# Gated cross-attention and top-2 expert block on one core: where and when the query projection runs

## What was changed

The query's projection is taken out of `misc_ps` and goes to `q_ps`, columns 312 to 439 of the first bank of the scores. It is issued last of the three projections instead of first, behind a wait for the exponentials of the first softmax half of the sequence before (which read that bank), and tells its readers by a semaphore of its own, `query_ps`. On VectorE the additions that make x and the logits stand ahead of the low half of the query instead of behind it, and they wait for `proj_ps`, which now comes with the logits' matmul and starts to count at step 3. No arithmetic is added or removed.

```diff
--- before.py
+++ after.py
@@ -221,6 +221,7 @@
         av_ps = ps("av_ps", [T, 512])
         misc_ps = ps("misc_ps", [128, 512])
         turned_rows = pair_ps[:, 1, T:4 * T]
+        q_ps = s_ps[:, 0, CH * LK:CH * LK + T]
         count_ps = s_ps[:, 2, CH * LK + 8:CH * LK + 8 + (XB + 1) * E]
         last_count_ps = av_ps[:, 0:(XB + 1) * E]
         table_ps = [misc_ps[0:1, 2 * T + 16:2 * T + 16 + 2 * TILES], av_ps[0:1, T:T + 2 * TILES]]
@@ -251,6 +252,7 @@
         turn_ps = sem("turn_ps")
         turn_sb = sem("turn_sb")
         proj_ps = sem("proj_ps")
+        query_ps = sem("query_ps")
         qh_done = sem("qh_done")
         q_done = sem("q_done")
         s_done = sem("s_done")
@@ -804,9 +806,9 @@
                     at(act, back_ps, k - 2)
                     nc.scalar.activation(oT[:, :], av_ps[:, 0:2 * T], ACT.Copy).then_inc(sums_sb, 1)
                 if has(k, 0):
-                    act.wait_ge(proj_ps, k + 1)
+                    act.wait_ge(query_ps, k + 1)
                     at(act, s_done, 2 * k - 2)
-                    nc.scalar.activation(qst[:, u % 2, 0, :], misc_ps[:, 0:T], ACT.Identity,
+                    nc.scalar.activation(qst[:, u % 2, 0, :], q_ps, ACT.Identity,
                                          bias=bq_col[:, 0:1]).then_inc(qh_done, 1)
                 if has(k, 1):
                     exponentials(1)
@@ -1145,25 +1147,25 @@
                     maxima(1)
                 if has_group(k, u):
                     routing_mid(group(u, turn))
-                if has(k, 0):
-                    dve.wait_ge(qh_done, k + 1)
-                    nc.vector.scalar_tensor_tensor(out=qst[:, u % 2, 1, :], in0=misc_ps[:, 0:T], scalar=bq_col[:, 0:1],
-                                                   in1=qst[:, u % 2, 0, :].bitcast(F32), op0=ALU.add,
-                                                   op1=ALU.subtract).then_inc(q_done, 1)
                 if has(k, 3):
                     b = k - 3
-                    dve.wait_ge(proj_ps, k + 1)
+                    dve.wait_ge(proj_ps, k - 2)
                     dve.wait_ge(xbo_done, b + 1)
                     nc.vector.tensor_tensor(xs[:, b, :], misc_ps[:, T:2 * T], xs[:, b, :], ALU.add).then_inc(x2_done, 1)
                 if has(k, 5):
                     b = k - 5
-                    dve.wait_ge(proj_ps, k + 1)
+                    dve.wait_ge(proj_ps, k - 2)
                     if isinstance(b, int) and b == 0:
                         dve.wait_ge(wg_in, 32)
                     if has_group(k, u) and u == 5:
                         dve.wait_ge(route, group(u, turn) * ROUTE + 2)
                     nc.vector.tensor_tensor(logits[:, (u - 5) % XB, :], misc_ps[:, 2 * T:2 * T + E], bg_rows[:, :],
                                             ALU.add).then_inc(logit_done, 1)
+                if has(k, 0):
+                    dve.wait_ge(qh_done, k + 1)
+                    nc.vector.scalar_tensor_tensor(out=qst[:, u % 2, 1, :], in0=q_ps, scalar=bq_col[:, 0:1],
+                                                   in1=qst[:, u % 2, 0, :].bitcast(F32), op0=ALU.add,
+                                                   op1=ALU.subtract).then_inc(q_done, 1)
                 if k == TURN_TABLE:
 
                     nc.vector.tensor_copy(tile_table[:, 0, :, :], table_ps[0].rearrange("p (a n) -> p a n", a=2)
@@ -1511,10 +1513,6 @@
                     pe.wait_ge(turn_sb, k + 1)
                     if isinstance(k, int) and k == TURN_TABLE + 1:
                         pe.wait_ge(table_done, 1)
-                    if has(k, 0):
-                        if isinstance(k, int) and k == 0:
-                            pe.wait_ge(q_weights_in, 32)
-                        last = nc.tensor.matmul(misc_ps[:, 0:T], wq[:, :], tT[:, 0:T], start=True, stop=True)
                     if has(k, 3):
                         last = nc.tensor.matmul(misc_ps[:, T:2 * T], tT[:, T:2 * T], wo[:, :], start=True, stop=True)
                     if has(k, 5):
@@ -1524,7 +1522,15 @@
                                                 start=True, stop=True)
                     if isinstance(k, int) and k == TURN_TABLE:
                         last = turn_table(0)
-                    last.then_inc(proj_ps, 1)
+                    if has(k, 3) or has(k, 5):
+                        last.then_inc(proj_ps, 1)
+                    if has(k, 0):
+                        if isinstance(k, int) and k == 0:
+                            pe.wait_ge(q_weights_in, 32)
+                        if has(k, 1):
+                            pe.wait_ge(exp_done, 2 * k - 1)
+                        nc.tensor.matmul(q_ps, wq[:, :], tT[:, 0:T], start=True, stop=True,
+                                         skip_group_check=True).then_inc(query_ps, 1)
                 if has(k, 1):
                     less_maxima(1)
                 if has(k, 2):
```

## The program it belongs to

```python
x = x + tanh(g_xattn) * attention(layernorm(x), ctx, ctx, Wq, bq, Wk, bk, Wv, bv, Wo, bo)
x = x + tanh(g_ffn) * experts(layernorm(x), Wg, bg, W1, b1, W2, b2)

def attention(q, k, v, ...):
    qh, kh, vh = heads(q @ Wq + bq), heads(k @ Wk + bk), heads(v @ Wv + bv)
    return concat(softmax(qh @ kh.T / sqrt(8)) @ vh) @ Wo + bo

def experts(x, ...):
    gate = softmax(x @ Wg + bg)          # 8 experts
    w, idx = top_k(gate, 2); w = w / sum(w)
    return sum over the two of w * (gelu(x @ W1[e] + b1[e]) @ W2[e] + b2[e])
```

## The kernel as it stood

| quantity | value |
|---|---|
| median of 3 runs | 671.08 us (670.66 to 672.06) |
| the profiled execution: own time / span | 670.22 us / 668.5 us |
| granted TensorE clock, mean | 0.991 |
| busy: TensorE matmul / weight load | 630.0 us (94%) / 548.4 us (82%) |
| busy: VectorE / ScalarE / GpSimd | 508.6 (76%) / 463.5 (69%) / 443.2 us (66%) |
| chain that ended last | PE 80%, DVE 9%, issue 5%, ACT 3% |

### One profiled run, no edit

One profiled execution on the slowest core, in us unless ns is written; L12 is line 12 of the kernel. 1 busy time (PEld: TensorE's weight loads), 2 busy tenths in 40 slices (PEclk: granted clock), 3 DMA queues, 4 the chain that ended last, 5 costly groups with the idle time before them and its releaser, 6 DMA issues.

```text
span 668.5 us, 20740 instructions
## 1 busy us (share of the span) xinstructions
PE 630.0 (94%) x6044; PEld 548.4 (82%) x6044; DVE 508.6 (76%) x1845; ACT 463.5 (69%) x1235; POOL 443.2 (66%) x572
## 2 busy tenths in 40 slices
PE   3999999999999999999999979999999999999991
PEld 1777877777878788778777768999999999999991
DVE  5577778889887788888788766777766666678876
ACT  2566677777777777777777766766455555588887
POOL 6444334467777777777777777777777777566663
PEclk9999999999999999999999998999999999999997
DMA  4121561172352322222112412345333223356787
GB/s 112 21 56 28 152 175 23 26 189 49 43 117 38 76 51 51 68 43 46 38 38 47 98 56 65 92 110 124 89 93 90 81 89 91 90 180 176 201 270 226
DMA packets 104505, 61.96 MB, mean 93 GB/s; under 512 B 57698, under 2 KB 93924, under 8 KB 104420
## 3 DMA queue, kind: packets, MB, share of 16 engines
q1 hardware_dynamic: 95200, 42.96, 27.7%
q0 software_dynamic: 8768, 17.86, 8.0%
q10 hardware_dynamic: 452, 0.15, 0.1%
HBM read 30.33 MB, written 24.07 MB: 81 GB/s over the span
## 4 chain that ended last, share of the span: by engine, by line
PE 80%; DVE 9%; issue 5%; ACT 3%; DVEq 1%; POOL 0%; ACTq 0%; POOLq 0%
PE pair_ps L1588 16%; PE pair_ps L1435 8%; PE av_ps L1452 7%; PE s_ps L1425 5%; PE s_ps L1402 5%; PE s_ps L1572 4%; PE s_ps L1574 4%; PE s_ps L1573 4%; PE misc_ps L1517 4%; PE av_ps L1449 4%; PE pair_ps L1495 3%; PE misc_ps L1478 3%; PE misc_ps L1519 2%; PE misc_ps L1555 2%; PE misc_ps L1472 2%
## 5 line engine op out<-in xcount | busy, mean ns | idle before, releaser
L707 POOL DMA_INDIRECT expert_out<-late,row_now x142 | 148.5, 1046 | 57.6 <-issue 37.7
L863 ACT ACTIVATE late<-s_ps,late 128x256 f32<-128x256 f32 x284 | 111.2, 475 | 59.4 <-PE s_ps L1574 58.0
L685 POOL DMA_INDIRECT routed<-soon x128 | 129.5, 1012 | 33.6 <-issue 32.0
L1588 PE MATMUL pair_ps<-late 128*128 128x128 f32 x1136 | 139.0, 276 | 0.3 <-ACT late L863 0.3
L1588 PEld LDWEIGHTS pair_ps<-late 128*128 128x128 f32 x1136 | 133.6, 193 | 0.5 <-ACT late L863 0.5
L654 POOL TENSOR_TENSOR rstd<-mean_var,half_power 128x2 f32<-128x2 f32 (+1 forms) x69 | 49.5, 717 | 108.4 <-DVE mean_var L1117 108.1
L968 DVE TENSOR_REDUCE mx<-s_ps 128x8 fp32r<-128x616 f32 x128 | 102.2, 798 | 10.3 <-PE s_ps L1402 8.4
L763 ACT ACTIVATE soon<-pair_ps 128x512 f32<-128x512 f32 x128 | 76.4, 597 | 38.7 <-PE pair_ps L1435 37.0
L1572 PE MATMUL s_ps<-km 128*128 128x256 f32 x284 | 86.2, 303 | 0.0
L1435 PE MATMUL pair_ps<-ident,soon 128*128 128x128 f32 x512 | 80.8, 281 | 0.7 <-ACT soon L763 0.7
L1573 PE MATMUL s_ps<-km 128*128 128x256 f32 x284 | 80.6, 284 | 0.0
(11 more groups left out here) (205 smaller groups left out, 1481.2 us busy)
## 6 DMA issues: line engine op xcount, KB each, us to landing
late<-routed SPq DMA_DIRECT2D x71, 129.0 KB
soon<-expert_out SPq DMA_DIRECT2D x16, 512.0 KB, 4.8
km<-kst SPq DMA_DIRECT2D x248, 19.2 KB
xs<-in_x SPq DMA_DIRECT2D x8, 512.0 KB, 5.0
arena<-in_L_ffn_W SPq DMA_DIRECT2D x2, 2048.0 KB, 9.0
out_x<-xs SPq DMA_DIRECT2D x16, 256.0 KB
expert_out<-late,row_now POOLq DMA_INDIRECT x142
soon<-v_rows SPq DMA_DIRECT2D x128, 3.2 KB
```

The lines of the kernel that those rows point to most:

```text
L685: nc.gpsimd.indirect_dma_start(out=routed, out_offset=bass.IndirectOffsetOnAxis(ap=nrow[:, d, c, D + 1:D + 2].bitcast(I32), axis=0), in_=n ...
L707: nc.gpsimd.indirect_dma_start(out=expert_out, out_offset=bass.IndirectOffsetOnAxis(ap=row_now[:, u, s_:s_ + 1], axis=0), in_=yb[:, u, s_, ...
L863: nc.scalar.activation(hT[:, v, c, :], st_ps[:, v, c // 2, (c % 2) * TILE:(c % 2 + 1) * TILE], ACT.Gelu_apprx_tanh, bias=wbuf[:, v, O_B1 + ...
L1588: last = nc.tensor.matmul(pair_ps[:, u % 2, s_ * D:(s_ + 1) * D], hT[:, u % 2, c, s_ * 128:(s_ + 1) * 128], wbuf[:, u % 2, O_W2 + c * D:O_ ...
```

## Forecast, written ahead of the run

TensorE was taken to bound the attention pipeline, at about 5.8 us a step. Some 0.15 us net per step over about 60 steps, 9 us, with the expert stage untouched, gave 662 us, range 655 to 672.

## Measured

Run time went down by 1.7%.

The kernel after takes 659.83 us (median, 657.96 to 662.53) against 671.0 us before: ratio 0.983, 95% interval 0.980 to 0.986, 11.2 us less. (The ratios in this document are those on record; they are not the quotients of the two medians and can differ from them by up to 0.003.) Measured again on another chip the ratio was 0.984 (0.981 to 0.987). The profiled execution took 662.53 us, span 660.8 us against 668.5 us, at a mean granted clock of 0.983 against 0.991.

What follows compares the result with a forecast made beforehand.

Steps and rivals of the forecast that it cites:

- This step of the forecast: TensorE before the keys' or values' projection: with x and logits in front, a wait of 0.2 to 0.3 us goes.
- The stall before the query: TensorE's new wait for the first exponentials before the query's projection: expected between nothing and 0.1 us.
- The rival: ScalarE's signal reaches TensorE late (0.28 us): query stalls 0.2 us, TensorE loses up to 0.1 a step, 677 us; slower 0.15.
- What comes back: Price inside a step: high half up to 0.1 us later, second exponentials end at about 245.12 instead of 245.04.
- the term: Net gain per attention step after the price of the new wait: some 0.15 us.
- The sum: Some 0.15 us net per step over about 60 steps, 9 us, with the expert stage untouched.

## Review

### Why the prediction was right

The forecast was 662 us in a range of 655 to 672; the kernel took 659.83 us against 671.0. The main cause of the 11 us is the one it named: TensorE no longer waits before the projection of the next keys or values. That idle time was 6.5 us in the window from 200 to 390 us, 0.20 us a step, and is zero after; over steps 3 to 62 the kernel gains 0.21 us a step, 12.6 us in all. Over the same 29 steps of both kernels the other idle times of TensorE's weight loads are equal within 0.3 us a group, and the stretch is 6.4 us shorter for the 6.5 us of waiting that went.

**Why the wait goes.** This step of the forecast argued that the logits' addition came late only because it stood behind the low half of the query, which waits for ScalarE. That holds, and two runs show that it takes both the order and the new bank. With the low half put back in front, and all else changed, the wait grew to 0.31 us a step and the kernel took 679.2 us, 1.0% more than before on the same chip. With x and logits in front but all three projections in one bank, the query first, it took 682.6 us, 1.5% more: ScalarE's high half then has to wait for the logits' addition, and TensorE for the low half. The forecast saw the order of VectorE's work as the gain and left out that the bank is what permits it. The Trainium skill (PSUM — Partial Sum Buffer, "PSUM bank collisions raise a hardware error") says that two engines may not touch the same bank and quadrant at once, even when both read; no run here tried that, but the waits that keep to it are what the one-bank kernel was seen to pay for (in the step read TensorE waited 0.41 us for the low half before the values).

**The stall before the query.** The query's projection now has to wait for the first exponentials. With that projection issued last, the stall was put at nothing to 0.1 us, and it is 0.0 in the running pipeline: in one step read the exponentials ended at 238.98 us, 0.07 us before the query's weight load. The rival, that ScalarE's signal comes 0.28 us late, is refuted. Where TensorE did wait for these exponentials, with the query put first of the three, they ended at 253.29 us and the weight load began at 253.34. The 0.28 us read off the kernel before were no delay of a signal: TensorE was still busy for 0.11 us of them (to 242.88), and 0.17 us is the idle time that stands behind its matmuls of 32 columns in every step. With the query put first, and so the wait exposed, a step took 0.2 us more than before and the kernel 684.5 us.

**What comes back.** The high half and with it the second exponentials were to end 0.1 us later in the step, the scores to start about 0.3 us earlier, and some 0.15 us net to remain; the step from 0.3 to 0.15 was not worked out. Counted from the first projection's weight load, over the 31 steps from 200 to 385 us, the high half did move by 0.1 us (its start from 0.87 to 0.98), but the second exponentials did not: they end 1.99 us after that load in both kernels (median). The scores start 0.20 us earlier on average (from 2.47 to 2.27). So nothing of the 0.2 us came back: the term was 0.15 and measured 0.21.

**What was missing.** The sum multiplied one steady step by 60 and overlooked the first ones. In steps 1 and 2 no output or logits projection stands before the query, so the wait for the exponentials lies bare: TensorE stood 0.93 us idle in step 1. It also stayed at its lower clock for longer (four transposes begun at 25.96 us took 1.11 us, where before, begun at 24.71, they took 0.66), and step 3 began 3.35 us late. With the first three queries left in the old bank that delay was absent in two traces. But only part of it is the wait's own: with the low half put back in front, which leaves the program up to step 2 as it is, the same 0.93 us of idle time stood in step 1, yet the transposes, begun at 25.48 us, took 0.66 us, and step 3 began only 0.93 us late. The larger part hangs on when the full clock comes; that the new wait is what puts it off was not shown. Too small a gain per step and an unseen loss at the start, 0.06 us times 60 against 3 us, cancelled in the profiled execution: that the sum came out near the truth is partly luck.

**What stays open.** The profiled execution is only 7.7 us shorter in span: 12.6 us won, less 3.35 us at the start, less 1.6 us in the passage to the experts, where TensorE ran at half clock for about 10 us instead of 3.5. In a second one, with 3.5 us at half clock, nothing was lost in the passage and the span was 9.7 us shorter. The median of the measured times is 11.2 us lower; where the rest comes from no trace shows. Leaving the first three queries in the old bank puts the kernel 3.7 to 4.1 us ahead of the kernel after at step 3 in the traces, and only 0.7 us in the medians of one chip. Why is not settled: two late key transfers took 1.9 us of it in one trace, and in executions where the full clock comes early, as in the one above, the start costs less; how often that is so was not measured.

### What to carry to other kernels

When several results share one PSUM bank, the engines that read them out queue up behind each other and the next writer waits for the last of them. Give the result with the longest read-out (here ScalarE first, then VectorE) a bank of its own and let the short readings that free the shared bank go first; do both, since here each without the other cost time (1.0% and 1.5%). A borrowed bank brings a wait for its other user, so issue the work that needs it last, behind work that covers the wait (issued first, it turned the gain into a loss of 1.8%), and look separately at the first steps of the pipeline, where that cover does not exist yet.

### What the runs showed of the hardware

TensorE paused where the shape of its tile changed. At full clock its weight loads show at least 0.16 us idle before the 32-row score matmuls, 0.19 us between these and the following 128-row transposes, 0.12 us before the 32-column matmuls and 0.17 us behind them, mostly as "issue", in all profiled kernels. The Trainium skill (TensorEngine Tiling (Array Packing), "Key Properties") says that changing the tiling mode drains TensorE; the traces agree, and give 0.12 to 0.19 us per change, though no run here kept one tile shape throughout to test it. Such a pause can look like the latency of a semaphore that happened to fire shortly before.

A signal from ScalarE released a waiting TensorE within 0.05 us (253.29 to 253.34, in the kernel with the query first; also the median over 30 of its steps).

The stretch at half clock between attention and experts was not the same in each execution of one program: for the kernel after, the granted clock from 385 to 420 us was 0.85 in one profiled execution and 0.95 in the other, on another chip.

Nor was the moment when TensorE reached its full clock at the start: with one and the same program up to step 2, four transposes begun at 25.48 to 25.96 us took 0.66 us in one profiled execution and 1.11 us in three.
